# The small sums of a group's shifts: VectorE in three parts instead of GpSimd

### What does this kernel compute?

```python
scores = einsum('bhqd,bhkd->bhqk', q, k) / sqrt(hd)          # 16 heads of 32, 512 x 512
truth_penalty = sigmoid(truth_gate) * (norm(k, axis=-1) * 0.01)
logp = log_softmax(scores)
entropy = -sum(exp(logp) * logp, axis=-1)
balance_adjustment = sigmoid(balance_gate) * (entropy / log(S) * 0.1)
order_bonus = sigmoid(order_gate) * (position_bias * 0.05)
justice_adjustment = sigmoid(justice_gate) * ((mean_score - scores) * 0.1)
smoothness = -abs(scores[..., 1:] - scores[..., :-1]).mean(axis=-1)
harmony_smooth = sigmoid(harmony_gate) * (smoothness * 0.1)
scores = scores - truth_penalty + balance_adjustment + order_bonus + justice_adjustment + harmony_smooth
attn = softmax(scores)
out = einsum('bhqk,bhkd->bhqd', attn, v)
```

### Which lines change?

The same sum is computed by nine operations instead of thirteen (a scaling and an addition become one operation), on VectorE, three at the end of each of steps 1, 2 and 3 of the next group. Each operation but the last waits for its own end.

```diff
+                    def shift_part(g, part):
+                        s = group_columns(g)
+                        w = ph["w"]
+                        log_z, knorm, ent, acc, top = (w[:, j, :] for j in (0, 2, 3, 4, 5))
...
+                        def add(out, x, j, y, op=ALU.add):
+                            chained(dve.scalar_tensor_tensor(out=out, in0=x, scalar=factor(j), in1=y,
+                                                             op0=ALU.mult, op1=op))
+                        if part == 0:
+                            dve.wait_ge(ph["lns"], 3 * (g + 1))
+                            dve.wait_ge(ph["ent"], GT * (g + 1))
+                            dve.wait_ge(ph["z_inv"], g + 1)
+                            chained(dve.tensor_tensor(ent, ent, ph["U"][:, s], ALU.mult))
+                            chained(dve.tensor_tensor(ent, log_z, ent, ALU.subtract))
+                            chained(dve.tensor_scalar(acc, knorm, factor(C_T), None, ALU.mult))
+                        elif part == 1:
+                            add(acc, ent, C_B, acc)
+                            add(acc_ht, mean, C_J, acc_ht)
+                            differed(dve, GT * (g + 1))
+                            add(acc, ph["Ab"][:, s], C_H, acc)
+                        else:
+                            add(top, ph["nmax"][:, s], C_A, acc, ALU.subtract)
+                            chained(dve.tensor_tensor(acc, top, acc, ALU.add))
+                            if g >= 1:
+                                dve.wait_ge(ph["shift_h"], g)
+                            dve.tensor_scalar(ph["r"][:, :], acc, factor(C_RA), None, ALU.mult).then_inc(ph["shift"], 1)
+                    def chained(ins):
+                        nonlocal chain
+                        chain += 1
+                        ins.then_inc(ph["chain"], 1)
+                        dve.wait_ge(ph["chain"], chain)
...
                         if i == 0 and G + 1 < NG:
                             split_query(G + 1)
+                        if 1 <= i <= 3 and 1 <= G <= NG:
+                            shift_part(G - 1, i - 1)
                         if i == 2 and 1 <= G and G + 1 < NG:
                             stats(G + 1)
...
                 def _(pool):
-                    def shift(g):
-                        pool.wait_ge(ph["lns"], 3 * (g + 1))
-                        scale(acc, knorm, C_T)
-                        scale(by_head(t), mean, C_J)
-                        join(acc, acc, t, ALU.add)
-                        pool.wait_ge(ph["ent"], GT * (g + 1))
-                        pool.wait_ge(ph["z_inv"], g + 1)
-                        join(ent, ent, ph["U"][:, s], ALU.mult)
-                        join(ent, log_z, ent, ALU.subtract)
-                        scale(t, ent, C_B)
-                        join(acc, acc, t, ALU.add)
-                        differed(pool, GT * (g + 1))
-                        scale(t, ph["Ab"][:, s], C_H)
-                        join(acc, acc, t, ALU.add)
-                        scale(top, ph["nmax"][:, s], C_A)
-                        join(top, top, acc, ALU.subtract)
-                        join(acc, top, acc, ALU.add)
...
                     for G in range(NG + 2):
-                        if 1 <= G <= NG:
-                            shift(G - 1)
                         if G + 1 < NG:
                             low(G + 1, q32, QH, QL, ph["q_parts"])
```

More of the change, by code:

```diff
@@ L856, in maximum, with factor @@
                             .then_inc(ph["maxed"], 1)
+                    def shift_part(g, part):
+                        s = group_columns(g)
+                        w = ph["w"]
+                        log_z, knorm, ent, acc, top = (w[:, j, :] for j in (0, 2, 3, 4, 5))
+                        mean = ph["stat"][:, g % GROUPS, 1].rearrange("p t h -> p h t")
+                        acc_ht = acc.rearrange("p (h t) -> p h t", h=HG)
+                        def factor(j):
+                            return coef[:, j:j + 1]
+                        def add(out, x, j, y, op=ALU.add):
[19 more added lines that the diff above has]
+                            dve.tensor_scalar(ph["r"][:, :], acc, factor(C_RA), None, ALU.mult).then_inc(ph["shift"], 1)
+                    chain = 0
+                    def chained(ins):
[3 more added lines that the diff above has]
+                        dve.wait_ge(ph["chain"], chain)
                     def exponents(G, j):
@@ L941, in _ @@
                 def _(pool):
[L942 to L949, removed]
                     def low(g, full, hi, lo, done):
@@ L966, in key_products @@
                                            ALU.subtract).then_inc(ph["dk_ready"], 1)
-                    def shift(g):
[L970 to L985, removed]
-                        pool.wait_ge(ph["lns"], 3 * (g + 1))
-                        scale(acc, knorm, C_T)
-                        scale(by_head(t), mean, C_J)
-                        join(acc, acc, t, ALU.add)
-                        pool.wait_ge(ph["ent"], GT * (g + 1))
-                        pool.wait_ge(ph["z_inv"], g + 1)
-                        join(ent, ent, ph["U"][:, s], ALU.mult)
-                        join(ent, log_z, ent, ALU.subtract)
-                        scale(t, ent, C_B)
-                        join(acc, acc, t, ALU.add)
-                        differed(pool, GT * (g + 1))
-                        scale(t, ph["Ab"][:, s], C_H)
-                        join(acc, acc, t, ALU.add)
-                        scale(top, ph["nmax"][:, s], C_A)
-                        join(top, top, acc, ALU.subtract)
-                        join(acc, top, acc, ALU.add)
-                        if g >= 1:
-                            pool.wait_ge(ph["shift_h"], g)
-                        pool.tensor_scalar(ph["r"][:, :], acc, factor(C_RA), None, ALU.mult).then_inc(ph["shift"], 1)
                     def residual(u):
```

### Where does the old version spend its time?

How to read it: one execution, slowest core, us unless ns; L and a number is a source line. 1 busy time by engine, 2 the same in 40 slices (tenths; PEclk the granted TensorE clock), 3 DMA queues, 4 the chain that set the end, 5 groups by cost and what they waited for, 6 DMA issues and landing times. The chain is left out here.

```text
span 1738.2 us, 20485 instructions
## 1 busy us (share of the span) xinstructions
PE 1531.4 (88%) x6816; PEld 1041.8 (60%) x6816; DVE 1071.0 (62%) x2012; ACT 784.6 (45%) x1680; POOL 471.3 (27%) x522
## 2 busy tenths in 40 slices
PE   4589898889898999998999998888888877999998
PEld 3354444444444455436888886666666655888886
DVE  5388777777777787613545545666767665455443
ACT  2177676666666677641211212544444432112110
POOL 0175555555555322200101103322222221011010
PEclk9679999999999999989999998999999889999999
DMA  6956566556555544007000001000000004100000
GB/s 213 110 90 101 93 122 104 97 85 111 86 91 88 102 63 56 25 1 297 1 1 0 1 1 49 25 1 1 0 1 1 1 1 184 41 25 25 1 25 25
DMA packets 64407, 101.70 MB, mean 59 GB/s; under 512 B 5524, under 2 KB 26780, under 8 KB 64304
## 3 DMA queue, kind: packets, MB, share of 16 engines
q1 hardware_dynamic: 64304, 100.40, 28.1%
HBM read 48.59 MB, written 13.63 MB: 36 GB/s over the span
## 5 line engine op out<-in xcount | busy, mean ns | idle before, releaser
L1121 PE MATMUL bank<-ffn_nH,ffn_wf 128*128 128x512 f32 x768 | 301.6, 393 | 13.1 <-DMA ffn_wf<-ffn_q 13.1
L1121 PE MATMUL bank<-ffn_nL,ffn_wf 128*128 128x512 f32 x768 | 301.0, 392 | 0.0
L1180 ACT ACTIVATE ffn_h<-bank,col 128x512 f32<-128x512 f32 x96 | 66.2, 690 | 409.4 <-PE bank L1121 409.4
L1211 DVE SCALAR_TENSOR_TENSOR ffn_h<-bank,col,ffn_h 128x512 f32<-128x512 f32 x96 | 72.1, 751 | 273.2 <-PE bank L1121 273.2
L576 PE MATMUL bank<-att_Ds,att_Qs 96*128 96x512 f32 x256 | 173.5, 678 | 57.3 <-DVE att_Ab L894 52.5
L774 ACT ACTIVATE att_PT<-bank,coef 128x512 f32<-128x512 f32 x256 | 175.1, 685 | 104.9 <-PE bank L591 103.4
L732 ACT ACTIVATE att_E<-bank,att_nmax 128x512 f32<-128x512 f32 x256 | 175.6, 686 | 68.8 <-DVE att_nmax L855 68.7
L899 DVE SCALAR_TENSOR_TENSOR att_E<-bank,att_nmax,att_E 128x512 f32<-128x512 f32 x256 | 189.6, 741 | 2.8 <-ACT att_E L732 2.3
L1068 POOL TENSOR_TENSOR X<-X,ffn_N 128x512 f32<-128x512 f32 x28 | 35.4, 1294 | 567.2 <-DVE ffn_N L1201 567.2
L855 DVE TENSOR_REDUCE att_nmax<-bank 128x1 f32<-128x512 f32 x256 | 174.2, 681 | 8.6 <-PE bank L566 8.3
L1121 PEld LDWEIGHTS bank<-ffn_nH,ffn_wf 128*128 128x128 f32 x768 | 145.7, 190 | 44.2 <-DMA ffn_wf<-ffn_q 13.7
(11 more groups left out here) (166 smaller groups left out, 2942.5 us busy)
## 6 DMA issues: line engine op xcount, KB each, us to landing
ffn_wf<-ffn_q SPq DMA_DIRECT2D x24, 768.0 KB, 11.7
att_Ds<-att_tmp SPq DMA_DIRECT2D x48, 256.0 KB, 5.8
att_Ks<-att_tmp SPq DMA_DIRECT2D x48, 256.0 KB, 5.8
att_Qs<-att_tmp SPq DMA_DIRECT2D x48, 256.0 KB, 10.2
ffn_q<-wreg SPq DMA_DIRECT2D x36, 256.0 KB, 10.3
X<-x SPq DMA_DIRECT2D x8, 1024.0 KB, 6.3
out<-X SPq DMA_DIRECT2D x16, 256.0 KB, 2.0
wreg<-w_gate SPq DMA_DIRECT2D x12, 256.0 KB, 3.1
```

Source lines behind the costliest of these rows:

```text
L1121: mm = pe.matmul(bank[2 * j + i % 2][:, :], w[:, k, :], part[:, k, :], start=(k == 0 and part is ph["nH"]), stop=(k == KT - 1 and part is ...
```

### How fast was the old version?

| what | value |
|---|---|
| median of 3 runs | 1736.8 us |
| profiled execution, its own time | 1739.79 us |
| its span | 1738.2 us |
| PE busy | 1531.4 us (88%) |
| DVE busy | 1071.0 us (62%) |
| ACT busy | 784.6 us (45%) |
| POOL busy | 471.3 us (27%) |
| attention alone, 100 to 500 us: PE / DVE / ACT / POOL busy | 354 / 303 / 275 / 229 us of 400 |
| 600 to 700 us, without weight pieces: PE / DVE / ACT / POOL | 95 / 83 / 80 / 27 us of 100 |

### What was expected?

The prediction took TensorE and VectorE, coupled within a step or two, as the path, without GpSimd. About 1 us paid per group over 15 or 16 groups gave 1736.8 + 16 = 1753 us, range 1739 to 1769.

### What happened to the run time?

Slower: a run takes 0.72% more time than it did.

| | before | after |
|---|---|---|
| median | 1736.11 us (4 runs, 1733.9 to 1737.26) | 1748.91 us (4 runs, 1746.0 to 1749.37) |
| ratio after / before | | 1.0072, 95% interval 1.0054 to 1.0089 |
| profiled execution: its time, its span | 1739.79, 1738.2 us | 1748.58, 1746.8 us |
| PE / DVE / ACT / POOL busy | 1531.4 / 1071.0 / 784.6 / 471.3 us | 1534.4 / 1100.0 / 787.7 / 411.7 us |

The change costs 12.8 us. Sixty microseconds of work have left GpSimd, 29 have come to VectorE, and the kernel is slower.

What follows compares the result with a forecast made beforehand.

Steps and rivals of the forecast that it cites:

- GpSimd is not on the path: Attention stage: GpSimd has the shifts ready 5.7 us before TensorE turns them, so removing its thirteen small operations frees nothing.
- The nine operations cost 0.25 to 0.3 us each: VectorE, ends of steps 1, 2 and 3: nine operations of 16 columns add some 2.3 us a group, 0.8 us a step.
- The w_down load moves with the steps: VectorE's largest wait, 67.5 us in 11 stays: the load is issued after TensorE's sixth step, so it does not follow GpSimd.
- About 1 us of the 2.3 us is paid in a group: TensorE, from step 3 on: about 1 us a group reaches it, the rest sinks into waits; 16 us over 15 or 16 groups.
- The other side: GpSimd rounds weight pieces earlier, the w_down load follows, saving half a microsecond or more in 11 groups: about 1730 us; faster 0.10.

### Why was the prediction right in its time and wrong in its sharing out?

The main cause of the 12.8 us is VectorE's own time: 2.1 us a group of small operations, put where VectorE has no gap and TensorE waits for it. Nine spare operations at the same places, whose results nothing reads, with the shifts left on GpSimd, made the kernel before 16.2 us slower (1754.38 against 1738.15 us). And it is paid early in the loop only (a pass is one turn of the loop over groups, and the shifts are computed in passes 1 to 16): with the shifts on VectorE in passes 1 to 5 alone the kernel took 1748.93 us, with them in passes 6 to 16 alone 1735.49 us, against 1738.15 us for the kernel before beside them. Passes 2 to 5 alone grew by 11.4 us in the changed kernel, by 11.1 with VectorE in passes 1 to 5 alone and by 11.8 with the spare operations.

- **GpSimd is not on the path; taking thirteen operations off it frees nothing anyone waits for.** Nearly so. GpSimd had the shift ready 5.7 us before TensorE turned it, and in the eleven later groups moving the shifts changed nothing that can be measured (1735.49 us, ratio 0.9991, 0.9981 to 1.0001). What the prediction did not see is that GpSimd's large additions then come earlier and out of the way of VectorE's small operations: with GpSimd keeping its shifts, the same kind of small operation took 375 instead of 223 to 240 ns on VectorE, and passes 6 to 13 grew by 6.2 us instead of 0.8.
- **The nine operations cost 0.25 to 0.3 us each, 2.3 us a group.** A little high: 0.18 to 0.24 us each, and 0.69 + 0.80 + 0.62 = 2.1 us a group from the start of a part to VectorE's next work.
- **The w_down load moves with the steps, so its wait takes nothing up.** Right: VectorE's waits for it are 67.5 us before and 67.3 us after. With the load issued earlier in both kernels the waits vanish and the change costs 18.2 us (1677.02 against 1658.78 us), so it was not this wait that made the delay stay.
- **About 1 us of the 2.3 us is paid in a group, the rest sinks into waits, in 15 or 16 groups: 16 us.** This is the step that failed, twice, and the errors cancelled: that 16 us came near the 12.8 is luck. The estimate was worked out on the group at 318 us, which is pass 6, the first with output projections on TensorE. There TensorE is busy 36.8 of 37.0 us once the w_down load is early, and in that pass the change cost 0.4 us, not 1. In passes 2 to 5, which the prediction did not price, a pass has eight matmuls less, VectorE sets the pace in steps 2 to 6, and the change cost 2.5, 3.0, 3.2 and 2.8 us, more than all the time that was added. One group was taken for sixteen. That the missing projections make the difference is read from the two kinds of pass; no run moved them. Pass 1 grew by 1.8 us in the changed kernel, but by 0.0 us with the same nine operations in the kernel that has them in passes 1 to 5 alone, so what it pays stays open.
- **Left out: the clock.** In pass 4 TensorE's waits for VectorE in steps 3 to 5 grew from 0.64 to 2.13 us, and its granted clock, 1.00 there before, fell to 0.59 and 0.56 in the two windows of 2 us behind them; in passes 2 and 3 it fell in the same way. With the w_down load issued earlier in both kernels, where nothing else disturbs a pass, pass 5 held its clock and grew by 2.0 us, and passes 2 to 4, where it fell, by 3.1 to 3.2 us. So of some 3 us a pass, 2 are VectorE's time and about 1 is TensorE at the lower level of its clock; that share rests on one pass that held against three that fell. In pass 5 of the changed kernel itself the clock held behind these waits too, and the 2.8 us contain a longer fall later in the pass, behind the wait for w_down.
- **The other side: GpSimd rounds earlier, the load follows, about 1730 us.** It did not come. GpSimd waited longer for VectorE's masks (181.9 us instead of 122.6), since these come later and GpSimd earlier.

The sum for the stage: 13.2 us in passes 1 to 5, 0.8 us in 6 to 13, -1.5 us in 14 and 15. The two traces differ by 8.6 us in span, not 12.8: the stage of after started its first pass 1.8 us later, before any changed instruction had run (the seven kernels start it between 107.9 and 112.6 us), and between pass 16 and the first matmul of the next layer before took 62.0 us and after 57.1, with the clock at 0.74 over 20 us of it before and at 1.00 after. This end of the stage differs between kernels by where the clock falls. In the changed kernel and in the one with VectorE in passes 6 to 16 alone the granted clock is 1.00 in pass 15 and in the 20 us where before had 0.74; in the three with GpSimd's shifts there (before, VectorE in passes 1 to 5 alone, and the spare operations) it falls at both places. From the start of pass 14 to the end the first two take 4 to 7 us less than the other three. So the change may give back some microseconds there, which would also help the 1735.49 us of the kernel with VectorE in passes 6 to 16. With the load earlier passes 14 and 15 pay 2.8 us instead, and what decides it stays open.

### What carries over to other kernels?

Where a loop has passes of two kinds, price a move in a pass of each kind: which engine sets the pace can change between them, as here with eight matmuls more or less, and the same 2.1 us were paid in full and more in one kind (2.5 to 3.2 us) and hardly in the other (0.4 us or less). Busy shares of a quarter and of 62% did not tell it: 29 us were added to one engine and 60 us taken off another, and the time rose by 12.8. When small operations make TensorE wait, price the holes twice: once as idle time and once for the clock behind them, which here fell in three of the four passes.

### What did the runs show of the hardware that was not expected?

- The same holes did not always bring the clock down. In the changed kernel with the earlier load TensorE was busy 0.60 and 0.56 of 2 us at the same place of passes 3 and 5; the next window was granted 0.70 in pass 3 and 1.00 in pass 5. The clock's fall is what tells the two passes apart on TensorE and VectorE, whose instructions are the same; pass 3 grew by 1.2 us more than pass 5.
- VectorE's small operations stretch while GpSimd works on SBUF: in the kernel with the spare operations three of 16 columns spanned 1.69 us across a GpSimd addition of 1.28 us, and 0.76 us in passes 1 to 4, before that addition is part of a pass. The Trainium skill, SBUF — State Buffer, section SBUF: two separate sides, has a pair of ports shared by the two as an exclusive lock, which a VectorE operation with two SBUF inputs also needs against a GpSimd operation that reads SBUF. The trace agrees with that: the spare scalar_tensor_tensor operations, which read two SBUF tiles, end 0.58 us after GpSimd's addition does and took 375 ns on the mean, against 223 to 240 ns in the changed kernel, where both of GpSimd's additions are over before them.
- One DMA issue moved ahead of its neighbours in SyncE's order took 77 us off the kernel before (1658.78 against 1735.66 us), more than the 67.5 us for which VectorE had waited for it. The granted clock rose with it, from a mean of 0.92 to 1.00 in nine of passes 2 to 11, and from 0.96 in pass 5.
